# A graph layer on one core: own-row gate products computed beside the last gather instead of in the node update

**Profiler page.** One profiled execution on the slowest core, in us unless ns is written; L12 is line 12 of the kernel. 1 busy time (PEld: TensorE's weight loads), 2 busy tenths in 40 slices (PEclk: granted clock), 3 DMA queues, 4 the chain that ended last, 5 costly groups with the idle time before them and its releaser, 6 DMA issues. The chain is left out here.

```text
span 3824.2 us, 80496 instructions
## 1 busy us (share of the span) xinstructions
PE 2884.8 (75%) x14287; PEld 1842.0 (48%) x14288; DVE 2470.2 (65%) x6553; ACT 1746.8 (46%) x4026; POOL 1937.3 (51%) x1852
## 2 busy tenths in 40 slices
PE   3568987777767777767777756666799999369985
PEld 3322124444434444434444444444577777269984
DVE  5379997888877888878888832222355554754442
ACT  1004544555544555544555555555322222236663
POOL 1010015677765777755777777777200000348884
PEclk9769999999989999989999955555799997579997
DMA  6100015677765777755777777777311112324445
GB/s 211 41 1 0 0 39 149 184 202 201 201 165 145 199 201 201 200 157 158 202 202 201 202 196 210 209 209 209 113 55 55 55 55 68 115 43 74 75 72 111
DMA packets 197975, 514.83 MB, mean 135 GB/s; under 512 B 34133, under 2 KB 77859, under 8 KB 197280
## 3 DMA queue, kind: packets, MB, share of 16 engines
q0 software_dynamic: 148192, 446.07, 44.4%
q1 hardware_dynamic: 49440, 64.95, 5.3%
q10 hardware_dynamic: 288, 3.20, 0.3%
HBM read 473.63 MB, written 46.82 MB: 136 GB/s over the span
## 5 line engine op out<-in xcount | busy, mean ns | idle before, releaser
L967 POOL DMA_INDIRECT rows<-split_rows,other x1568 | 1545.1, 985 | 961.1 <-issue 407.2
L1127 PE MATMUL gps<-rows,hot 128*128 x1952 | 727.2, 385 | 527.8 <-SPq L945 253.6
L993 ACT ACTIVATE apart<-ramp,minus 128x128 f32<-128x128 f32 x1952 | 676.9, 394 | 964.8 <-PE gps L1129 953.5
L1127 PEld LDWEIGHTS gps<-rows,hot 128*128 128x128 f32 x1952 | 435.0, 223 | 922.0 <-issue 921.6
L711 PE MATMUL e_pp<-e_to_tile,e_to_slot 125*128 125x488 f16 x3200 | 844.3, 377 | 25.0 <-DVE e_to_tile L636 11.0
L1075 DVE TENSOR_TENSOR acc<-acc,gps 128x258 f32 x976 | 413.2, 423 | 607.7 <-PE gps L1129 579.0
L629 DVE SCALAR_TENSOR_TENSOR e_to_slot<-ramp,e_colsum,e_parts 125x256 f16<-125x256 f16 x1600 | 751.9, 474 | 2.4 <-DVE e_before L619 1.9
L1129 PE MATMUL gps<-rows,hot 128*128 x1952 | 611.7, 326 | 0.0
L636 DVE TENSOR_SCALAR e_to_tile<-ramp,e_before 125x488 f16<-125x488 f16 x1500 | 536.9, 358 | 0.0
L997 ACT ACTIVATE hot<-apart,g_one 128x256 fp32r<-128x256 f32 x976 | 496.0, 508 | 31.7
L1129 PEld LDWEIGHTS gps<-rows,hot 128*128 128x128 f32 x1952 | 447.6, 229 | 0.7
(11 more groups left out here) (336 smaller groups left out, 4204.6 us busy)
## 6 DMA issues: line engine op xcount, KB each, us to landing
rows<-split_rows,other POOLq DMA_INDIRECT x1568
split_rows<-both SPq DMA_DIRECT2D x49, 257.0 KB, 3.2
uparts<-split_rows SPq DMA_DIRECT2D x49, 257.0 KB, 2.7
raw<-in_w_dram SPq DMA_DIRECT2D x16, 512.0 KB, 4.3
x_rows<-ux SPq DMA_DIRECT2D x49, 128.0 KB, 1.7
x_rows<-x SPq DMA_DIRECT2D x49, 128.0 KB, 1.7
ux<-in_x_dram SPq DMA_DIRECT2D x48, 128.0 KB, 2.5
X<-in_x_dram SPq DMA_DIRECT2D x6, 896.0 KB, 10.4
```

The source lines that it names most:

```text
L967: nc.gpsimd.indirect_dma_start(out=rows[:, at:at + SPLIT].bitcast(F32), out_offset=None, in_=A.split_dram[:, :], in_offset=bass.IndirectOf ...
L993: last = nc.scalar.activation(apart[:, q % 2, g, :], T.ramp32[:, :], ACT.Square, bias=minus[:, ch % 2, bass.ds(t, 1)])
L1127: nc.tensor.matmul(ps[:, q % 2, 0:ACOLS], w, rows[:, bass.ds(at + g * SPLIT, ACOLS)], start=g == 0, stop=False)
```

**Old kernel.**

- time before, median of 3: 3833.09 us (3828.0 to 3835.64)
- the profiled execution: its time: 3826.03 us
- the profiled execution: its span: 3824.2 us
- TensorE busy over the span: 75%
- GpSimd busy over the span: 51%
- VectorE busy over the span: 65%

**Computes.**

```python
xn = _layernorm(x)
input_in = _srgnn_conv(xn, W_in, b_in, src, dst, n)     # mean over edges of xn[src] @ W.T + b
input_out = _srgnn_conv(xn, W_out, b_out, dst, src, n)
gi = concatenate([input_in, input_out]) @ W_ih.T + b_ih
gh = xn @ W_hh.T + b_hh
reset_gate = sigmoid(i_r + h_r)
input_gate = sigmoid(i_i + h_i)
new_gate = tanh(i_n + reset_gate * h_n)
out = (1 - input_gate) * xn + input_gate * new_gate
x = x + out + mix(xn)
x = x + ffn(_layernorm(x))
```

**Patch.**

`last_gather` is a new block between `aggregate` and `update`. It holds the fourth chunk's gather and, in the first 49 of its 61 rounds of four visits (shifted by the lag of each step), the own-row products of one node block: load the split row (257 KB), add its two parts, two transposes, split, 13 matmuls of 512 columns, two copies from PSUM, and a store of 128x1024 values (512 KB) to `pre_rows`, both transfers issued by ScalarE's queue. `update` loads `pre_rows`, drops those 13 matmuls and two transposes of each block, and adds the stored values on VectorE, with a new 128x512 addition ahead of the sigmoid. Three additions of each block stand on GpSimd, and the copy of `x1` into `acc` is gone. The methods of `Gather` are the gather's former code; their bodies, where not shown, are unchanged. The separate semaphores of chained VectorE steps become one.

```diff
+PRE = 4 * D
...
+NCH = 2 * CHUNKS
...
+class Gather:
...
+    def relay(self, nc, sp, ch):
+
+
+        def one_round(i):
+            _, last = nc.values_load_multi_w_load_instructions(
+                self.last_visit[0:1, ch % 2, bass.ds(i * RING, RING)], engines=(mybir.EngineType.SP,),
+                min_val=1, max_val=NCH * VISITS + RING,
+                skip_runtime_bounds_check_because="the table's values are counts of visits")
+            for q in range(RING):
+                sp.wait_ge(self.got[q], (i * RING + ch * UNITS) * (UNIT * 16 // RING) + UNIT * 16)
+                sp.sem_inc(self.landed, 1)
+                sp.wait_ge(self.pe_done, last[q] & 1023)
+                sp.sem_inc(self.free, 1)
...
-def aggregate(nc, A, T, acc, s):
+def aggregate(nc, A, T, G, acc, s):
...
-            for ch in range(NCH):
-                with act.Fori(ch * ROUNDS, (ch + 1) * ROUNDS) as i:
+            for ch in range(NCH - 1):
                 with act.Fori(ch * ROUNDS, (ch + 1) * ROUNDS) as i:
...
+def last_gather(nc, A, T, G, W, acc, s):
+    ctx = ExitStack()
+    with ctx:
+        def sb(name, shape, dt=F32):
+            return ctx.enter_context(nc.sbuf_tensor(name, shape, dt))
+        ch = NCH - 1
+        parts = sb("bparts", [P, 2, SPLIT])
+        xn = sb("bxn", [P, 2, D])
+        thi = sb("bthi", [P, 2, 2 * P], F32R)
+        tlo = sb("btlo", [P, 2, 2 * P], F32R)
+        pre = sb("bpre", [P, 2, PRE])
+        ones2 = sb("bones", [2, P], F32R)
+        pt = ctx.enter_context(nc.psum_tensor("bpt", [P, 2, 2 * P], F32))
+        po = ctx.enter_context(nc.psum_tensor("bpo", [P, 2, 2, 512], F32))
+        block = ctx.enter_context(nc.Block())
+        xn_ok, tr_ok, hi_ok, lo_ok, prods, copied, ones_ok = (
+            s(f"b_{n}") for n in ("xn", "tr", "hi", "lo", "prods", "copied", "ones"))
+        rows_in, pre_out = ([s(f"b_{n}{k}") for k in range(2)] for n in ("rows", "out"))
+        def rounds(eng, visits, *stages):
+            lag = max(n for _, n in stages)
+            def one_round(i, k, static):
                 for q in range(RING):
-                    totals(NCH - 1)(i * RING + q, q, 0)
+                    visits(i * RING + ch * VISITS + q, q)
+                    for (f, n), at in stages_at:
+                        if at == q and (not static or 0 <= i - n < NBLK):
+                            f(i - n, (k - n) % 2)
+            stages_at = [(st, at) for at, st in zip(places[eng], stages)]
+            start = lag + 2 + lag % 2
+            for i in range(start):
+                one_round(i, i % 2, True)
+            pairs_of = (NBLK - start) // 2
+            with eng.Fori(0, pairs_of) as j:
+                for k in range(2):
+                    one_round(j * 2 + (start + k), k, False)
+            for i in range(start + 2 * pairs_of, NBLK + lag):
+                one_round(i, i % 2, True)
+            with eng.Fori(NBLK + lag, ROUNDS) as i:
+                for q in range(RING):
+                    visits(i * RING + ch * VISITS + q, q)
+        places = {}
+        @block.sync
+        def _(sp):
+            G.relay(nc, sp, ch)
+        @block.gpsimd
+        def _(pool):
+            G.gathers(nc, pool, A, ch)
+        @block.scalar
+        def _(act):
+            def load(b, k):
+                if behind(b, 2):
+                    act.wait_ge(xn_ok, b - 1)
+                act.dma_start(parts[:, k, :], A.split_dram[bass.ds(b * P, P), :]).then_inc(rows_in[k], 16)
+            def split(b, k):
+                act.wait_ge(tr_ok, b + 1)
+                if behind(b, 2):
+                    act.wait_ge(prods, b - 1)
+                nc.scalar.copy(thi[:, k, :], pt[:, k, :]).then_inc(hi_ok, 1)
+            def store(b, k):
+                act.wait_ge(copied, 2 * b + 2)
+                act.dma_start(A.pre_dram[bass.ds(b * P, P), :], pre[:, k, :]).then_inc(pre_out[k], 16)
+            act.wait_ge(G.decoded, ch + 1)
+            places[act] = (0, 2, 3)
+            rounds(act, lambda n, q: G.one_hot(nc, act, T, ch, n, q), (load, 0), (split, 1), (store, 4))
+            for k in range(2):
+                act.wait_ge(pre_out[k], 16 * len(range(k, NBLK, 2)))
+        @block.vector
+        def _(dve):
+            def whole_rows(b, k):
+                dve.wait_ge(rows_in[k], (b - k) * 8 + 16)
+                if behind(b, 2):
+                    dve.wait_ge(tr_ok, b - 1)
+                nc.vector.tensor_tensor(xn[:, k, :], parts[:, k, 0:D], parts[:, k, ACOLS:], ALU.add).then_inc(xn_ok, 1)
+            def low(b, k):
+                dve.wait_ge(hi_ok, b + 1)
+                nc.vector.tensor_tensor(tlo[:, k, :], pt[:, k, :], thi[:, k, :].bitcast(F32), ALU.subtract).then_inc(lo_ok, 1)
+            def copy(b, k, o):
+                dve.wait_ge(prods, b + 1)
+                if behind(b, 2):
+                    dve.wait_ge(pre_out[k], (b - k) * 8)
+                nc.vector.tensor_copy(pre[:, k, o * 512:(o + 1) * 512], po[:, k, o, :]).then_inc(copied, 1)
+            def lagged(n, q):
+                if behind(n, ch * VISITS + 1):
+                    G.add(nc, dve, acc, ch, n - 1, (q - 1) % RING)
+            nc.vector.tensor_scalar(ones2[:, :], T.ident[0:2, :], 0.0, 1.0, ALU.mult, ALU.add).then_inc(ones_ok, 1)
+            places[dve] = (0, 3, 1, 2)
+            rounds(dve, lagged, (whole_rows, 1), (low, 1), (lambda b, k: copy(b, k, 0), 3), (lambda b, k: copy(b, k, 1), 3))
+            G.add(nc, dve, acc, ch, NCH * VISITS - 1, RING - 1)
+        @block.tensor
+        def _(pe):
+            def transposes(b, k):
+                pe.wait_ge(xn_ok, b + 1)
+                if behind(b, 2):
+                    pe.wait_ge(lo_ok, b - 1)
+                for q in range(2):
+                    last = nc.tensor.transpose(pt[:, k, q * P:(q + 1) * P], xn[:, k, q * P:(q + 1) * P], T.ident[:, :])
+                last.then_inc(tr_ok, 1)
+            def products(b, k, o):
+                pe.wait_ge(lo_ok, b + 1)
+                if behind(b, 2):
+                    pe.wait_ge(copied, 2 * b - 2)
+                out, part_of = po[:, k, o, :], (0, 2)[o]
+                if o:
+                    nc.tensor.matmul(out, ones2[:, :], W.aux[0:2, 3 * D:5 * D], start=True, stop=False)
+                for q in range(2):
+                    h, l = (t[:, k, q * P:(q + 1) * P] for t in (thi, tlo))
+                    nc.tensor.matmul(out, h, part(W.hi, part_of, 4 + q), start=not o and not q, stop=False)
+                    nc.tensor.matmul(out, h, part(W.lo, part_of, 4 + q), start=False, stop=False)
+                    last = nc.tensor.matmul(out, l, part(W.hi, part_of, 4 + q), start=False, stop=q == 1)
+                if o:
+                    last.then_inc(prods, 1)
+            pe.wait_ge(ones_ok, 1)
+            places[pe] = (1, 0, 2)
+            rounds(pe, lambda n, q: G.total(nc, pe, ch, n, q), (transposes, 1), (lambda b, k: products(b, k, 0), 2),
+                   (lambda b, k: products(b, k, 1), 2))
...
 def update(nc, A, T, W, acc, s):
...
+        pre = sb("upre", [P, 4, PRE])
...
+                sp.dma_start(pre[:, k, :], A.pre_dram[bass.ds(b * P, P), :]).then_inc(rows_in[k], 16)
...
                 nc.scalar.copy(thi[:, k, 0:4, :].rearrange("p a b -> p (a b)"), pt[:, 0, :])
-                nc.scalar.copy(thi[:, k, 4:6, :].rearrange("p a b -> p (a b)"), pt[:, 1, 0:2 * P])
-                nc.scalar.copy(thi[0:6, k, 6, :], pt[0:6, 1, 2 * P:3 * P]).then_inc(hi_ok, 1)
+                nc.scalar.copy(thi[0:6, k, 4, :], pt[0:6, 1, 0:P]).then_inc(hi_ok, 1)
 
             def gate(b, k):
-                act.wait_ge(gates, b + 3)
-                nc.scalar.activation(rz[:, k, :], po[:, k, 0, :], ACT.Sigmoid).then_inc(sig_ok, 1)
+                act.wait_ge(rz_ok, b + 1)
+                nc.scalar.activation(rz[:, k, :], rz[:, k, :], ACT.Sigmoid).then_inc(sig_ok, 1)
                 act.wait_ge(pre_ok, b + 1)
                 nc.scalar.activation(nn[:, k, :], nn[:, k, :], ACT.Tanh).then_inc(tanh_ok, 1)
...
+        @block.gpsimd
+        def _(pool):
+            def sums(b, k):
+                pool.wait_ge(rows_in[k], (b - k) * 12 + 48)
+                nc.gpsimd.tensor_tensor(xn[:, k, :], parts[:, k, 0:D], parts[:, k, ACOLS:], ALU.add).then_inc(whole_ok, 1)
+                nc.gpsimd.tensor_tensor(x0[:, k, :], x0[:, k, :], pre[:, k, 3 * D:4 * D], ALU.add).then_inc(pool_chain, 1)
+                pool.wait_ge(whole_ok, b + 1)
+                pool.wait_ge(pool_chain, b + 1)
+                nc.gpsimd.tensor_tensor(x0[:, k, :], x0[:, k, :], xn[:, k, :], ALU.add).then_inc(sum_ok, 1)
+            cycle(NBLK, 4, pool, sums)
...
             def means(b, k):
-                dve.wait_ge(rows_in[k], (b - k) * 8 + 32)
-                nc.vector.tensor_tensor(xn[:, k, :], parts[:, k, 0:D], parts[:, k, ACOLS:], ALU.add).then_inc(mean_ok, 1)
                 dve.wait_ge(tr_ok, b + 1)
                 for d in range(2):
```

(95 more changed lines are left out.)

108 lines of the change are left out of this document (88 added, 20 removed).

**Effect.** Faster: a run takes 3.1% less time than it did.

| | before | after |
|---|---|---|
| time, median of 4 | 3832.07 us | 3711.26 us (3708.74 to 3713.96) |
| ratio | | 0.9685 (95% interval 0.9668 to 0.9702) |
| span of the profiled execution | 3824.2 us | 3709.3 us |
| last gather: end of the sort to the last sum | 2205.9 to 2716.0: 510.1 us | 2209.8 to 2773.9: 564.1 us |
| update: first to last gate matmul started | 2727.3 to 3200.2: 472.9 us | 2783.5 to 3085.8: 302.3 us |

The end of the sort is the start of its last addition of one-hot parts (`e_to_slot`). The span is 114.9 us shorter: 170.6 us less in the update, 54.0 us more in the last gather, about 4 us more ahead of it and small terms besides.

The account below looks back on a forecast made before the run. The prediction took TensorE to bound the update and GpSimd's issue of gathers the last gather. It summed 3833 - 142 (update) + 40 (transfers) + 10 (barrier, fill) = 3741 us, and forecast 3742 us, range 3670 to 3815.

Parts of the forecast that it names:

- The update was bound by TensorE: Update: TensorE busy 100 us of 100 at full clock, 491 matmuls, 46 a block, so 9.4 us a block.
- The update would shrink by 142 us: Update: each of 49 blocks was to get 2.9 us shorter, 142 us in all.
- VectorE would become the limit: Update after the change: VectorE's in-order, unpipelined step put at 6.5 us a block, above TensorE's 5.7.
- TensorE was expected to need 5.7 us a block, by columns: Update: a block loses 6,912 of its 17,536 columns, leaving TensorE about 5.7 us.
- The last gather would lose 40 us to transfers and 10 to the barrier and the longer fill: Last gather: added loads and stores cost 40 us with queueing; new barrier and longer pipeline fill some 10 us.
- 0.75 + 0.33 = 1.08 of the DMA engines: Last gather: 96 GB/s added beside 209 GB/s overfills the DMA engines, 8% on 49 rounds.
- 9 us for queueing: Last gather: queueing of transfers, included in the 40 us that they were to cost.
- put the products at nothing because they would fit: Last gather: moved matmuls and transposes, about 3.7 us of a round of 8 us, fit at full clock.
- The clock would rise once the products came: Last gather: TensorE's clock, 0.50 before, was expected to be granted in full once TensorE is busy.
- the rival in which it stays at 0.50 with the products on top: Last gather: rounds take 12.5 us instead of 8, costing 220 us; about 3,910 us. Slower by over 0.2%: chance 0.09.

**Why the prediction came out right, and what in it was off.**

The kernel went from 3832.07 to 3711.26 us (ratio 0.9685, 0.9668 to 0.9702). 3742 us had been forecast, with 3670 to 3815 as the range. The main cause is that 13 matmuls of 512 columns and two transposes of each block left a stage in which TensorE was busy 100 us of 100. The stage that took them had TensorE busy for 60% at half clock, waiting for gathered rows. The update's matmuls span 302.3 us instead of 472.9, and the last gather takes 564.1 us instead of 510.1.

**The update was bound by TensorE: right, and shown.** The kernel before with only two additions moved to GpSimd and one copy dropped took 3833.34 us, ratio 1.0014. VectorE's part of the change brings nothing while the matmuls stay. How much of the 171 us would be lost without it, once they have gone, was not tested.

**The update would shrink by 142 us: the term was mis-sized, it was 171.** A block had been put at 9.4 us before and 6.5 after; the sigmoids follow each other at 9.62 and 6.15 us. The 9.4 came from dividing matmuls in a window by 46 a block, where the records have 47, since the small matmul that turns the auxiliary columns is recorded twice (491 / 47 makes 9.57 us). The 6.5 was a sum of VectorE's chain with handovers rounded up.

**VectorE would become the limit: right, but just.** TensorE was expected to need 5.7 us a block, by columns. With the statistics taken out of VectorE's loop a block still took 6.05 us, with TensorE at 100 us of 100. Columns alone undercount what is left: even from the measured 9.62 us a block they give 5.83. These are matmuls of the update before, in order of time, from the third group of products (seven matmuls, three cut here) and the transposes behind it:

```profile
2900.22 0.28 PE L1322 MATMUL upo<-whi,tlo 128*128 128x256 f32 x1
2900.43 0.49 PE L1318 MATMUL upo<-waux,thi 6*128 6x512 f32 x1
2900.85 0.50 PE L1320 MATMUL upo<-whi,thi 128*128 128x512 f32 x1
2901.19 0.39 PE L1321 MATMUL upo<-wlo,thi 128*128 128x512 f32 x1
2901.42 0.39 PE L1322 MATMUL upo<-whi,tlo 128*128 128x512 f32 x1
...
2902.34 0.60 PE L1309 MATMUL upt<-ident,ag 128*128 128x128 f32 x4
2902.78 0.38 PE L1309 MATMUL upt<-ident,uxn 128*128 128x128 f32 x2
2903.09 0.38 PE L1310 MATMUL upt<-ident,aux_st 128*6 128x128 f32 x2
```

Read start to start: a full matmul of 512 columns takes 0.23 us, but the one with six rows 0.42. The group of seven takes 1.91 us, the six others that went 1.38 and two transposes 0.31: 3.60 us, and 9.62 less that is 6.02. That is the 6.05 that the experiment gave. The rule that matmul busy time says little of the distance to the limit, and the share of weight loads says more, is in the Trainium skill, "Trainium Kernel Development and Optimization", under Performance Expectations. In this case both shares say the same: weight loads are busy 74.5 us of 100 in the update before and 74.3 with the statistics taken out, where TensorE binds in both, and 72.3 in the kernel after, where it waits a little; matmuls are busy 100, 100 and 97.6.

**The last gather would lose 40 us to transfers and 10 to the barrier and the longer fill: the sum came close (54), the reasons only in part, so some of it is luck.** Without the added transfers the stage took 520.2 us, without the own-row products 544.2, without both 518.2. So the division, with the last gather as a block of its own, costs 8.1 us (GpSimd pauses 12.75 us at the border instead of 6.08), transfers alone 26.0, products alone 2.0, and both together 17.9 more. The forecast summed shares, 0.75 + 0.33 = 1.08 of the DMA engines, and took 8% on 49 rounds as 31 us. The 26.0 us that transfers cost without products are near in size, but the reason is not borne out. There the engines were busy 0.90 to 0.91 of the time, and moved 286 GB/s: 77 GB/s more took 0.15 to 0.16 more of them, so an estimate from these windows is 0.20 for the 96 GB/s added, and 0.95 in all. The sum by shares was also blind to the kind of transfer: with the products and the stores but no loads, so two thirds of the added bytes, the stage took 529.0 us, only 8.8 more than without transfers, and the loads cost the other 35.1. Why is open. The forecast then added 9 us for queueing with no row behind it, and put the products at nothing because they would fit; the interplay of the two cost about twice the 9.

What that interplay looks like in the kernel after, in order of time:

```profile
2443.08 0.38 PE L986 MATMUL gps<-rows,hot 128*128 x1 [2.23 <-SPq L934]
...
2446.22 0.95 POOL L950 DMA_INDIRECT rows<-split_rows,other  x1 [2.40 <-SPq L936]
...
2446.56 0.80 PE L1274 MATMUL bpo<-whi,bthi 128*128 128x512 f32 x1
2447.16 0.63 PE L1275 MATMUL bpo<-wlo,bthi 128*128 128x512 f32 x1
...
2449.29 0.42 PE L986 MATMUL gps<-rows,hot 128*128 x1
...
2450.66 0.95 POOL L950 DMA_INDIRECT rows<-split_rows,other  x1 [2.23 <-SPq L936]
```

And the granted clock around it, the first of the three figures that end each line:

```profile
2435.00:2440.00 5.00, 4.53 (x23) 3.56 (x24) 1.83 (x5) 3.33 (x10) 3.78 (x4) 1.00 0.90 239
2442.00:2444.00 2.00, 0.92 (x6) 0.74 (x6) 0.00 (x0) 0.00 (x0) 1.52 (x2) 0.96 0.90 280
2444.00:2446.00 2.00, 1.45 (x6) 1.09 (x5) 1.02 (x2) 1.47 (x4) 0.00 (x0) 0.50 0.66 228
2448.00:2450.00 2.00, 2.00 (x8) 1.70 (x6) 0.00 (x0) 0.00 (x0) 0.43 (x1) 0.50 0.88 253
2452.00:2454.00 2.00, 1.72 (x11) 1.31 (x9) 1.07 (x3) 1.07 (x4) 1.69 (x2) 1.00 0.68 158
```

Rows land late and TensorE waits 2.23 us. By 2444 its granted clock has fallen from 1.00 to 0.50, and it stays there to 2450. Its matmuls of 512 columns then start 0.42 us apart instead of 0.23, and they stand ahead of the next visit. That visit frees its rows late, and GpSimd, with a ring of four units, pauses 2.2 us in turn. That this chain is what the 17.9 us are made of is read from the trace and was not isolated by a run.

**The clock would rise once the products came: right.** The granted clock of the last gather went from 0.50 to 0.85 to 0.90, to 0.93 to 0.98 with the transfers left out (2300 to 2600 us), and stayed at 0.50 with the products left out. So the rival in which it stays at 0.50 with the products on top, about 3910 us, did not come about, though the clock was not quite the full one that had been assumed.

**What to carry to other kernels.**

Work of a stage that one engine binds is nearly free in a stage where that engine waits for something else. The moved matmuls cost 2.0 us here by themselves, their traffic 26.0, and the two together about 18 more, so price the store and the load before the matmuls. Do not stop at a sum of busy shares: stores of 64 GB/s on top of 209 cost 8.8 us and loads of 32 more cost 35, while the DMA engines stood at no more than 0.91 in any 100 us shown. In a stage that is fed by gathers, look for the clock falling after a wait: here a wait of 2.2 us was followed by some 6 us at half clock. Once a stage's first limit is lifted, work out the second for every engine, start to start in the order of time and not by columns: here two limits lay 0.1 us a block apart, and taking a further 0.67 us off VectorE gave 0.1.

**What the runs showed of the hardware.**

The last addition of a block (L1427), with both inputs in SBUF, took 424 to 897 ns in the kernel after and 576 on average in one window, where VectorE's other steps of 128x256 on two inputs took 414 to 446. In the order of time of the kernel after it is long when it starts while GpSimd is in an addition of its own, one of the three of each block that the change put there:

```profile
2907.50 0.64 POOL L1370 TENSOR_TENSOR uxn<-uparts 128x256 f32<-128x256 f32 x1 [4.08 <-DMA ux<-in_x_dram]
2907.53 0.90 DVE L1427 TENSOR_TENSOR acc<-nn,ux 128x256 f32 x1 [0.15 <-DVE nn L1424]
...
2908.48 0.49 PE L1470 MATMUL upo<-waux,thi 6*128 6x512 f32 x1 [0.28 <-DVE acc L1427]
```

GpSimd's ends at 2908.14, VectorE's 0.29 us later, and TensorE had waited 0.28 us for it. All 49 blocks follow this. In 21 GpSimd's addition (L1370) had begun first, and VectorE's took 0.63 to 0.90 us and ended 0.27 to 0.29 us behind it. In the other 28 GpSimd's began later or not beside it, and VectorE's took 0.42 or 0.43. The Trainium skill, "SBUF — State Buffer", under Who interferes with whom, says that a VectorE instruction with two SBUF inputs contends with a GpSimd instruction that reads SBUF, and that the order of issue decides who blocks. This trace agrees, by the 21 and the 28 blocks, though no run here took GpSimd's additions out of the kernel after. Moving three additions to GpSimd thus gave some of their time back: about 5.4 us of VectorE's in the 21 blocks.

The time of a matmul with two or six rows was also unexpected: 0.42 us start to start at 512 columns, against 0.23 for 128 rows. In the kernel before it was 0.31 us at 256 columns (six rows), against 0.12, so the surplus was 0.19 us at either width.
